# A routed expert kernel: sorting the first unit on the chip, closer attention steps, biases moved between engines

**Trace summary.** One profiled execution on the slowest core, in us unless ns is written; L12 is line 12 of the kernel. 1 busy time (PEld: TensorE's weight loads), 2 busy tenths in 40 slices (PEclk: granted clock), 3 DMA queues, 4 the chain that ended last, 5 costly groups with the idle time before them and its releaser, 6 DMA issues. The chain is left out here.

```text
span 300.1 us, 8111 instructions
## 1 busy us (share of the span) xinstructions
PE 253.4 (84%) x2824; PEld 240.8 (80%) x2824; DVE 124.4 (41%) x584; ACT 129.5 (43%) x280; POOL 131.1 (44%) x160
## 2 busy tenths in 40 slices
PE   0784599999999999999979999499999999999000
PEld 0433599999999999989978998489999999999000
DVE  2386935335161228441853275132525323114320
ACT  3454433635355637463547346154363533333000
POOL 8146156255555450255614555005635563563450
PEclk9996599999999999999999999599999999999655
DMA  7998712852492139122253221812193229523220
GB/s 208 332 305 262 132 57 81 128 147 64 93 191 81 55 91 151 36 72 62 75 119 94 80 70 47 166 30 73 58 172 107 73 72 171 153 84 107 79 78 9
DMA packets 64303, 33.49 MB, mean 112 GB/s; under 512 B 35943, under 2 KB 60296, under 8 KB 64266
## 3 DMA queue, kind: packets, MB, share of 16 engines
q1 hardware_dynamic: 59114, 22.48, 33.4%
q0 software_dynamic: 4096, 8.40, 10.1%
q10 hardware_dynamic: 1056, 2.10, 2.1%
HBM read 10.00 MB, written 15.07 MB: 84 GB/s over the span
## 5 line engine op out<-in xcount | busy, mean ns | idle before, releaser
L1055 PE MATMUL bank<-w_s,h_s 128*128 128x128 f32 (+1 forms) x960 | 133.2, 282 | 0.0
L570 ACT ACTIVATE h_s<-bank 128x512 f32<-128x512 f32 x120 | 71.4, 595 | 109.9 <-PE bank L1037 107.5
L1055 PEld LDWEIGHTS bank<-w_s,h_s 128*128 128x128 f32 x960 | 117.6, 193 | 0.4
L479 POOL DMA_INDIRECT x_rows<-x_s,slot_i x64 | 63.0, 984 | 80.6 <-issue 33.9
L493 POOL DMA_INDIRECT back<-y_rows,slot_i x64 | 60.8, 950 | 77.7 <-DMA y_rows<-y_sb 33.5
L1035 PE MATMUL bank<-xT,w_s 128*128 128x128 f16 x480 | 88.2, 221 | 7.7 <-DMA xT<-x_rows 7.3
L1036 PE MATMUL bank<-xT,w_s 128*128 128x128 f16 x480 | 88.2, 221 | 0.0
L1037 PE MATMUL bank<-xT,w_s 128*128 128x128 f16 x480 | 88.2, 221 | 0.0
L806 DVE COPY y_sb<-bank 128x128 f32<-128x128 f32 x120 | 34.8, 290 | 122.0 <-PE bank L1057 121.6
L1035 PEld LDWEIGHTS bank<-xT,w_s 128*128 128x128 f16 (+1 forms) x480 | 47.9, 100 | 10.3 <-DMA xT<-x_rows 6.9
L1036 PEld LDWEIGHTS bank<-xT,w_s 128*128 128x128 f16 (+1 forms) x480 | 47.5, 99 | 1.5 <-issue 1.3
(11 more groups left out here) (108 smaller groups left out, 205.1 us busy)
## 6 DMA issues: line engine op xcount, KB each, us to landing
y_rows<-y_sb SPq DMA_DIRECT2D x56, 128.0 KB, 2.0
w_raw<-in_L_ffn_W ACTq DMA_DIRECT2D x2, 1024.0 KB, 8.2
w_s<-in_L_ffn_W SPq DMA_DIRECT2D x8, 256.0 KB, 5.4
x_rows<-nought SPq DMA_DIRECT2D x2, 960.0 KB, 9.0
res<-in_L_attn_x SPq DMA_DIRECT2D x4, 256.0 KB, 4.2
x_rows<-x_s,slot_i POOLq DMA_INDIRECT x64, 2.3
back<-y_rows,slot_i POOLq DMA_INDIRECT x64, 2.5
out<-res SPq DMA_DIRECT2D x3, 256.0 KB, 2.1
```

The costliest lines, as they stand in the source:

```text
L479: g.indirect_dma_start(x_rows[u % ROOMS], bass.IndirectOffsetOnAxis(ap=slot_i[:, l, c, t:t + 1], axis=0), x_s[:, t, :, :].rearrange("p h d ...
L570: s.activation(h_s[:, q % 3, :], up_ps[q % 3][:, :], ACT.Relu).then_inc(e_hi, 1)
L1055: mm(o[:, 0:D], h_s[:, q % 3, c * P:(c + 1) * P], w2_s[c][:, bass.ds(e, D)], start=(c == 0), stop=False, skip_group_check=True)
```

**Timings so far.**

| | us |
|---|---|
| median of 3 runs | 304.16 (303.72 to 304.3) |
| profiled execution, its own time | 301.81 |
| its span in the profile | 300.1 |
| TensorE (PE) busy | 253.4 (84%) |
| GpSimd (POOL) busy | 131.1 (44%) |
| ScalarE (ACT) busy | 129.5 (43%) |
| VectorE (DVE) busy | 124.4 (41%) |
| mean granted clock of TensorE | 0.933 |

**Computes.**

```python
x = x + 0.5 * ffn(layernorm(x))
x = x + attn(layernorm(x))
x = x + 0.5 * ffn(layernorm(x))

def ffn(x):                                   # T = 2048 tokens
    logits = x @ W_router + b_router
    top_vals, top_idx = top_k(logits, 2)      # weights: softmax over the two
    for e in range(8):
        h = relu(x @ W1[e] + b1[e])
        y = h @ W2[e] + b2[e]
        out += y * w[:, e]                    # w is 0 where e was not chosen

def attn(x):
    q, k, v = split(x @ Wqkv + bqkv)
    q, k = q / norm(q), k / norm(k)
    return (q * sum_over_tokens(k * v)) @ Wout + bout
```

**Modification.**

- Rows of unit 0 for its first 8 tiles no longer come through x_rows. `sort_rows` compares 1..128 with each token's place within expert j and gives a 0/1 matrix; `sort_unit` multiplies x_s by it into ps_b; `sorted_in` copies it to xT. The scatters of unit 0 stay, for its other 7 tiles.
- b1 is added in the fold of w1, by a second matmul with `top`, in place of 16 transfers into row 0 of w1_s.
- The router works on the raw rows: `res` is transposed, w_router is centred by a matmul, and the logits are multiplied by rstd.
- The bias b2 of the first 8 tiles of units 1 to 7 is added by VectorE in `expert_out`, not by a matmul.
- The 8 scatters of a unit are issued with no wait among them, ahead of `names`.
- The first layer's combination runs in halves, the first half 6 ticks ahead; attention takes 23 ticks (29 before), routing 6 (13), and unit 0 begins at tick 10 (30).
- Constants and loads stand in another order; the loads of b2_all and of the attention weights come later.

```diff
-    ATT = dict(first=0, second=2, stats=4, var=5, norm=7, bias=9, turn=11, xT=12, kv=14, v=15, query=14, q=15, qq=16,
-               kk=16, kxv=18, inverse=20, sums=23, weight=24, project=26, out=27)
-    ROUTE_LEN, PICK_LEN, ATT_LEN = 13, 6, 29
-    route0 = {0: 0, 1: 16, 2: 25, 3: 49}
-    pick = {0: 10, 1: 26, 2: 38, 3: 65}
-    begin = {0: 30}
+    EARLY = 6
+    ATT = dict(first=0, second=1, stats=2, var=3, norm=4, bias=6, turn=7, xT=8, kv=9, v=10, query=9, q=10, qq=11,
+               kk=12, kxv=14, inverse=15, sums=17, weight=18, project=20, out=21)
+    ROUTE_LEN, PICK_LEN, ATT_LEN = 6, 5, 23
+    route0 = {0: 0, 1: 11, 2: 21, 3: 39}
+    pick = {0: 5, 1: 15, 2: 27, 3: 45}
+    begin = {0: 10}
+    sort_at = {j: begin[0] + 2 * j - (3 if j else 2) for j in range(E)}
+    LOAD0 = 19
...
-                att[b] = max(begin[u] + 2 * tiles[u] + 4 + GAP + 14 * n, att[b - 1] + 14 if b else 0)
+                att[b] = max(begin[u] + 2 * tiles[u] + 5 + HALVES + 14 * n, att[b - 1] + 14 if b else 0)
...
-                    if u and n and n % PACK == 0:
-                        pool.wait_ge(s_done[u], 16 * n)
                     g.indirect_dma_start(x_rows[u % ROOMS], ...).then_inc(s_done[u], 16)
-                pool.wait_ge(s_done[u], 16 * 2 * TB * len(bs))
...
+            def sorted_in(j):
+                act.wait_ge(u_sort, j + 1)
+                s.activation(xT[0][:, :, j * P:(j + 1) * P], ps_b[:, 0:2 * P]..., ACT.Copy).then_inc(u_in, 1)
...
+            def sort_places():
+                v.scalar_tensor_tensor(out=local[:, :, :], in0=pre, scalar=1.0, in1=mask16[:, 0:TB, :], op0=ALU.add, op1=ALU.mult).then_inc(u_pos, 1)
+            def sort_rows(j):
+                dve.wait_ge(u_pos, 1)
+                if j >= 2:
+                    dve.wait_ge(u_sort, j - 1)
+                v.tensor_tensor(sort_s[:, j % 2, :, :], iota1[:, :].unsqueeze(1).to_broadcast((P, TB, P)),
+                                local[:, :, j:j + 1].to_broadcast((P, TB, P)), ALU.is_equal).then_inc(u_pick, 1)
...
-                v.tensor_copy(y_sb[u % 2][:, j, :], down_ps[q % 2][:, 0:D]).then_inc(e_y, 1)
+                if u and j < E:
+                    v.scalar_tensor_tensor(out=y_sb[u % 2][:, j, :], in0=b2_all[:, j * D:(j + 1) * D], scalar=W1_SCALE,
+                                           in1=down_ps[q % 2][:, 0:D], op0=ALU.mult, op1=ALU.add).then_inc(e_y, 1)
+                else:
+                    v.tensor_copy(y_sb[u % 2][:, j, :], down_ps[q % 2][:, 0:D]).then_inc(e_y, 1)
...
-                mm(fold_ps[k][:, :], centre[:, :], w1_raw[:, es, c * P:(c + 1) * P], start=True, stop=True).then_inc(w1_fold, 1)
+                mm(fold_ps[k][:, :], centre[:, :], w1_raw[:, es, c * P:(c + 1) * P], start=True, stop=False)
+                mm(fold_ps[k][:, :], top[:, k, :], b1_s[:, :], start=False, stop=True).then_inc(w1_fold, 1)
+            def sort_unit(j):
+                if j == 0:
+                    pe.wait_ge(r_lo, 1)
+                else:
+                    pe.wait_ge(u_in, j)
+                pe.wait_ge(u_pick, j + 1)
+                for h in range(2):
+                    for t in range(TB):
+                        r = mm(ps_b[:, h * P:(h + 1) * P], x_s[:, t, h, :], sort_s[:, j % 2, t, :], start=(t == 0), stop=(t == TB - 1))
+                r.then_inc(u_sort, 1)
...
             def product_up(u, j):
+                if u == 0 and j < E:
+                    pe.wait_ge(u_in, j + 1)
                 if u == 0 and j in (0, HALF):
-                    pe.wait_ge(b1_row[j // HALF], 16 * 2 * CH)
+                    pe.wait_ge(w1_lo, CH * (j // HALF + 1))
+                if q == 2:
+                    pe.wait_ge(w1_lo, 6)
```

More of the change, by code:

```diff
@@ L75, in macaron @@
     GAP = 20
+    HALVES = 16
     att = {}
@@ L161, in macaron @@
         pick2 = sb("pick2", [P, P], F16)
+        iota1 = sb("iota1", [P, P])
+        top = sb("top", [64, 2 * CH, P], F16)
+        local = sb("local", [P, TB, E])
+        sort_s = sb("sort_s", [P, 2, TB, P], F16)
         w1_raw = sb("w1_raw", [P, E, FF])
@@ L174, in macaron @@
         b2_raw = sb("b2_raw", [64, E * D])
+        b2_all = sb("b2_all", [P, E * D])
         b2_s = sb("b2_s", [P, E * D], F16)
         nought = sb("nought", [P, 2 * D], F16)
-        b1_raw = sb("b1_raw", [CH, E * P])
-        b1_s = [sb(f"b1_s{h}", [CH, E * P], F16) for h in range(2)]
+        b1_raw = sb("b1_raw", [64, HALF * P])
+        b1_s = sb("b1_s", [64, HALF * P], F16)
         R4 = LAYERS * BATCH * TB
@@ L252, in macaron @@
         b1_lo = sem("b1_lo")
-        b1_row = [sem(f"b1_row{g}") for g in range(2)]
+        u_pos = sem("u_pos")
+        u_pick = sem("u_pick")
+        u_sort = sem("u_sort")
+        u_in = sem("u_in")
         consts = sem("consts")
@@ L256, in macaron @@
         x_blank = [sem(f"x_blank{r}") for r in range(ROOMS)]
+        wr_mm = sem("wr_mm")
         wr_ok = sem("wr_ok")
+        bias_room = sem("bias_room")
         qkv_less = sem("qkv_less")
@@ L272, in macaron @@
         r_xT = sem("r_xT")
+        r_raw = sem("r_raw")
         r_lg = sem("r_lg")
@@ L327, in chunks @@
         def chunks(u):
+            if u == 0:
+                return [(E, E + 2), (E + 2, E + 4), (E + 4, tiles[0])]
             return [(k, min(k + CHUNK, tiles[u])) for k in range(0, tiles[u], CHUNK)]
@@ L344, in load_x, with load_b1 @@
                 sp.dma_start(res[:, b * TB:(b + 1) * TB, :], x_v[b]).then_inc(x_in[b], 16)
[L346 to L353, removed]
+            def load_b1(part, g):
+                r = 32 * part + g * CH
+                sp.dma_start(b1_raw[r:r + CH, :].rearrange("c (e n) -> c e n", e=HALF),
+                             b1[g * HALF:(g + 1) * HALF].rearrange("e (c n) -> c e n", c=CH)).then_inc(b1_in, 16)
             def load_down(g):
@@ L365, in _ @@
             load_x(0)
-            sp.dma_start(wr[:, :], w_router).then_inc(wr_in, 16)
-            sp.dma_start(wr_top[:, :], w_router[0:1, :].to_broadcast((P, E))).then_inc(wr_in, 16)
+            sp.wait_ge(bias_room, 1)
+            for part in range(2):
+                for g in range(2):
+                    load_b1(part, g)
             sp.dma_start(b_r[:, :], row(b_router).to_broadcast((P, E))).then_inc(br_in, 16)
-            sp.dma_start(b1_raw[:, :].rearrange("c (e n) -> c e n", e=E), b1.rearrange("e (c n) -> c e n", c=CH)).then_inc(b1_in, 16)
-            sp.wait_ge(consts, 4)
-            load_blank(0)
+            sp.wait_ge(bias_room, 2)
             for half in (0, 32):
                 sp.dma_start(b2_raw[half:half + 1, :], b2.rearrange("(a e) d -> a (e d)", a=1)).then_inc(b2_in, 16)
+            sp.wait_ge(consts, 6)
+            load_blank(0)
             load_x(1)
@@ L376, in _ @@
             load_down(1)
[L377 to L384, removed]
             def load_sorted(u):
@@ L395, in store_rows, with load_attention @@
                 sp.dma_start(y_rows[u][k * P:m * P, :].rearrange("(j p) d -> p j d", p=P), y_sb[u % 2][:, k:m, :]).then_inc(y_st[u], 16)
+            def load_attention():
+                sp.dma_start(b2_all[:, :], b2.rearrange("(a e) d -> a (e d)", a=1).to_broadcast((P, E * D))).then_inc(b2_rows, 16)
+                sp.dma_start(wqkv[:, :], w_qkv).then_inc(qkv_in, 16)
+                sp.dma_start(wqkv_top[:, :], w_qkv[0:1, :].to_broadcast((P, 3 * D))).then_inc(qkv_in, 16)
+                sp.dma_start(wout[:, :], w_out).then_inc(wo_in, 16)
+                sp.dma_start(b_o[:, :], row(b_out).to_broadcast((P, D))).then_inc(wo_in, 16)
             def store_last(b, t):
@@ L405, in _ @@
             for n in range(TICKS):
+                if n == 12:
+                    load_blank(1)
+                    load_x(2)
+                if n == LOAD0:
+                    load_sorted(0)
+                    load_x(3)
+                if n == 24:
+                    load_attention()
                 for u in due(n, begin, -9):
-                    load_sorted(u)
-                    if u == 0:
-                        load_b1_rows(1)
+                    if u:
+                        load_sorted(u)
                     if u == 1:
@@ L427, in _ @@
             g = nc.gpsimd
+            g.memset(ident[:, :], 0.0).then_inc(consts, 1)
+            g.memset(no_mean[:, :], -1.0 / P).then_inc(consts, 1)
+            pool.wait_ge(consts, 2)
+            g.affine_select(out=ident[:, :], in_=ident[:, :], compare_op=ALU.not_equal, fill=1.0, base=0,
+                            pattern=[[-1, P]], channel_multiplier=1).then_inc(consts, 1)
+            g.affine_select(out=no_mean[:, :], in_=no_mean[:, :], compare_op=ALU.not_equal, fill=1.0 - 1.0 / P, base=0,
+                            pattern=[[-1, P]], channel_multiplier=1).then_inc(consts, 1)
@@ new lines, in _ @@
+            g.affine_select(out=before16[:, :], in_=ones16[:, :], compare_op=ALU.is_gt, fill=0.0, base=0,
+                            pattern=[[1, P]], channel_multiplier=-1).then_inc(consts, 1)
+            pool.wait_ge(consts, 9)
```

(131 more changed lines are left out.)

93 lines of the change are left out of this document (42 added, 51 removed).

**Forecast.** TensorE was taken as nearly always busy from unit 0's first tile, so time is the stream's start, work, gaps and tail. -17 + 5 + 3 - 6.5 - 3 + 1.5 = -17 us gave 287 us, range 279 to 297 us.

**Outcome.** Change in run time: -4.1%.

The changed kernel takes 290.4 us (median of 10 runs, 288.85 to 292.81), the kernel before 303.32 us in its 10 (301.58 to 304.3). The ratio is 0.9585, 95% interval 0.9549 to 0.9621: 12.9 us less, where 17 were forecast. The profiled execution of the changed kernel took 292.5 us, near the upper end of its runs, with a span of 290.7 us; so the two traces lie 9.4 us apart, less than the medians.

What follows compares the result with a forecast made beforehand.

Steps and rivals of the forecast that it cites:

- The start: TensorE's first tile of unit 0, sorted by matmuls without the scatter round trip, at 17 to 18 us: about -17 us.
- The give-back: Unit 0's first eight tiles run slower behind the sort chain, +5 us; unit 1's routing now lies in the stream, +3 us.
- The gap: TensorE's 7.3 us wait for xT, mostly at a second-layer unit, should close through shorter attention, routing and wait-free scatters: -6.5 us.
- The biases: Of TensorE's 120 bias matmuls 56 go, each about 0.055 us of the stream; the replacing VectorE operation has slack: -3 us.
- Waits on the gathers: Closer attention steps leave the gathers less time, so in-order VectorE may block on them: +1.5 us.
- the strongest way to the other side: Unit 1 or unit 0's other seven tiles await scatters, gather waits stop the stream at every attention: about 306 us.

**Why the prediction was right in direction and 4 us too hopeful.**

**The outcome.** 12.9 us were gained (290.4 against 303.32 us). The largest part is the shorter way from the first layer's results to the second layer's units: with the combination, the attention steps, the second-layer routing and the scatters of units 4 to 7 as before, the kernel took 296.48 us, 6.1 us more, and TensorE waited 7.7 us for xT again; in the changed kernel it does not wait for it. Next comes the sort of unit 0: without it, GpSimd's order kept, the kernel took 294.97 us, 4.6 us more. The rest is not shown part by part. The two losses need not add up with those of other parts: the waits among the scatters, put back alone, cost 5.1 us. The bias matmuls moved to VectorE were not tried alone.

In the two traces, 9.4 us apart, nearly all of the shortfall against the forecast lies at the start: at the end of unit 0 the changed kernel is 1.8 us ahead where 9 were forecast (17 less the 5 and 3 given back), and behind it it gains 7.6 us where 8 were forecast. The changed kernel's trace is one of its slower executions, so its start may be worse than that of most.

**The start, forecast at -17 us: the step that failed.** The prediction put the first tile at 17 to 18 us, behind four fold blocks of w1, each priced by its VectorE part alone (0.68 us); it came at 25.71 us, 8.8 us earlier than before. What was mis-sized is the fold's work on TensorE. Six blocks, not four, stand ahead of the first tile in TensorE's program, each longer by the new b1 matmul (0.53 us). And TensorE ran them at half speed, 2.5 us a block: a pair of fp32 matmuls of 512 columns took 2.04 us early and 1.08 us late. The kernel before had shown this pace already, with 0.94 us for each of its first four. The fold began at 11.30 us, behind a wait of 3.0 us for b1 (in five runs of edited kernels it began at 9.60 to 9.88 us), and 14.4 us passed from there to the first tile. With 42 idle matmuls put ahead of the fold, pairs took 1.1 us from the second block on, the same stretch took 9.6 us, and the first tile came at 20.72 us. But with no such matmuls, in the run that undid only the second layer's chain, the stretch took 10.5 us and the first tile came at 20.12 us. So the half speed was worth 4 to 5 us at the first tile; how long it lasts differs from trace to trace, and what ends it is open. Even at the fast pace the first tile came about 3 us later than forecast.

**The give-back, forecast at +5 and +3 us.** Its size was about right for the two traces: of the 8.8 us at the first tile 1.8 were left at the end of unit 0, so 7.0 us were given back. The sort's own 64 matmuls take about 0.45 us a tile (from 26.39 to 26.84 us for the second), the two last fold blocks 2.65 us (27.28 to 29.93 us), and unit 1's transposes and logits stand there too. What had not been seen is a gain beside them: the stream starts behind the folds with no gap, so its first tiles run at a granted clock of 1.00; before they ran at 0.50 from 34.5 to 38.2 us, and they did so again, from 31.4 to 38 us, when the sort was taken out.

**The gap, forecast at -6.5 us.** Right in cause and size: 7.3 us of waiting for xT went, and undoing the chain brought 7.7 us of it back and cost 6.1 us in the median (7.4 us in its trace, from the end of unit 0 on). The reason given, shorter attention and routing together with freer scatters, holds only for all of it: with the attention steps alone put back there was no such wait, and 2.1 us, not clear of the spread, were lost. The forecast counted the wait alone. In the kernel before TensorE also ran at a granted clock of 0.55 (in the second line, near its end) behind its longest wait:

```profile
191.80 0.29 PE L1035 MATMUL bank<-xT,w_s 128*128 128x128 f16 x1 [4.93 <-DMA xT<-x_rows]
...
191.80:195.60 3.80, 3.80 (x28) 3.79 (x29) 0.00 (x0) 1.19 (x2) 0.00 (x0) 0.55 0.92 184
```

By that stretch of 3.8 us at about half the full clock some 1.7 us were lost besides the wait (an estimate); no run tells them apart in the median.

**The biases, forecast at -3 us.** 56 matmuls went and TensorE's step between fp16 matmuls is 0.055 us, 3.1 us by count. No run isolates this, so the gain stays a count. The VectorE instruction that took over lasts 0.29 us, as the copy did.

**Waits on the gathers, forecast at +1.5 us, and the strongest way to the other side.** In the changed kernel VectorE waits only 1.6 us for the first gather, and TensorE does not stand still behind it. The danger was real and near: with the waits among the scatters' transfers put back, the first gather began 4.2 us later and the kernel took 295.51 us; without the sort and with unit 3's scatter ahead of that gather it took 299.33 us, without the sort alone 294.97 us. In the run with these waits no unit waited for xT, so the freer scatters matter chiefly in the first layer, by letting GpSimd reach the first gather before the closer combination asks for it. The prediction had counted the freer scatters for the second layer's gap alone.

**What to carry to other kernels.**

Count every instruction that stands ahead of the awaited one in the engine's program, not only those it needs, and price early matmuls by their own rows in the trace (0.94 us here), not by those of later ones (0.56 us). When an engine's pace at the start differs between executions, one trace does not size the start. When steps are drawn closer, look for the in-order engine that serves two chains (here GpSimd, with scatters and gathers): one chain's issue order is the other's start time. An experiment that moves one stage in a tick table also changes the order on the shared queues; check that before its time is believed.

**What the runs showed of the hardware.**

**TensorE at half speed under a granted clock of 1.00.** Busy times by stretch in the changed kernel (TensorE first; granted clock, DMA share and GB/s last), then the same of the run with 42 idle matmuls put ahead of the fold:

```profile
11.30:16.30 5.00, 5.00 (x11) 1.31 (x11) 4.39 (x27) 1.90 (x4) 0.00 (x0) 1.00 1.10 336
16.30:21.60 5.30, 5.30 (x8) 1.23 (x7) 2.24 (x4) 1.19 (x2) 3.72 (x4) 1.00 1.15 302
```

```profile
11.30:16.30 5.00, 5.00 (x16) 1.57 (x16) 3.90 (x15) 1.39 (x3) 0.03 (x1) 1.00 1.15 336
```

The record says 1.00 in both, and the DMA traffic is alike, yet the fold matmuls of the first take 1.02 us each and those of the second 0.55. They are a factor of 1.9 apart, as at 1.2 and at 2.4 GHz; at the start of a kernel the record of the clock does not tell them apart, and only the durations do. Where the record does say 0.50, as before from 34.5 to 38.2 us, the up matmuls start 0.107 us apart, and 0.055 us apart at 1.00. The Trainium skill, "TensorE: Matmul & The Clock Gate", section "Wait — 56ns, not 53.3ns?", states 106.7 and 55.6 ns for 128 columns at the two levels; the trace agrees. The same page, section "Seeing it yourself", warns that the trace's clock events have been unreliable and are to be cross-checked; this case bears it out in the first 23 us of the changed kernel.

**The speed rose at a different moment from trace to trace.** The columns are the idle time of TensorE just ahead of the fold, the fold's start, and the start of the first fold instruction with the duration of the high speed, all in us. TensorE worked without a gap from the fold's start to that instruction in every one of them.

| kernel | idle ahead | fold starts | first at the high speed |
|---|---|---|---|
| changed | 2.96 | 11.30 | 23.43 |
| attention steps as before | 1.31 | 9.66 | 21.77 |
| scatter waits put back | 1.44 | 9.79 | 21.97 |
| sort undone | 2.55 | 9.88 | 22.00 |
| sort undone, order kept | 1.40 | 9.73 | 19.14 |
| second layer's chain undone | 2.32 | 9.60 | 13.72 |
| 42 idle matmuls ahead | none | 11.13 | 12.81 |
| before | none | 11.84 | 15.57 |

Neither the length of the idle stretch nor the kind of matmul sorts these rows: with 2.32 us of idleness the speed rose early, with 1.31 us late, and the matmuls of the fold are the same. The two kernels with no idle stretch ahead are both among the early ones, which one trace of each does not prove to be a rule. What decides is open.
